# Mixture-of-experts phase: three fp32r products, token rows out of the second product, gates per row

### What is the reference?

```python
def moe(x, Wr, W1, b1, W2, b2):               # x: 2048 x 128
    probs = softmax(x @ Wr.T)                 # 2048 x 8
    top_v, top_i = top_k(probs, 2)
    top_v = top_v / top_v.sum(-1)
    comb = zeros(2048, 8); comb[t, top_i] += top_v
    h = gelu(einsum('td,efd->etf', x, W1) + b1[:, None])     # 512 hidden per expert
    y = einsum('etf,edf->etd', h, W2) + b2[:, None]
    return einsum('etd,te->td', y, comb)

def fire_bias(...):                           # position bias of one attention, 256 x 256 x 16 heads
    h = relu(nd[..., None] * w1[0] + b1)      # 32 hidden per pair of positions
    return einsum('tsw,wh->hts', h, w2) + b2
```

### What does the change do?

In the mixture phase the input XN and the first weights are split into two fp32r parts each, and the first product becomes three fp32r products; GpSimd splits the weights, ScalarE and VectorE the input. The second product has H as stationary operand, 128 tokens at a time, and w2 as moving one, so tokens come out on partitions, and VectorE multiplies by a gate per partition and sums in `acc`. The sums are turned back at the end of the phase, by products with the identity added to b2 times the turned gates. The routing's VectorE chain runs in the same block as expert 0; the barrier between the blocks, the trip of the gates through DRAM and the loops are gone. In the position bias, Relu stands ahead of the copies of the queries and keys on ScalarE.

`exact_product`, which was there already, is three matmuls: high x high, high x low and low x high.

```diff
+            @block.gpsimd
+            def _(pool):
+                for e in range(EXPERTS):
+                    k = e % 2
+                    pool.wait_ge(w1ld[k], e // 2 * 16 + 16)
+                    if e >= 2:
+                        pool.wait_ge(up, (e - 1) * TILES)
+                    nc.gpsimd.tensor_copy(w1h[:, k, :], w1[:, k, :]).then_inc(whd, 1)
+                    pool.wait_ge(whd, e + 1)
+                    nc.gpsimd.tensor_tensor(w1l[:, k, :], w1[:, k, :], w1h[:, k, :].bitcast(FP32),
+                                            ALU.subtract).then_inc(wld, 1)
...
+                def hidden(s, f):
+                    e, c = divmod(s, NC)
+                    if f == 0 and c == 0:
+                        pe.wait_ge(wld, e + 1)
+                    if f == 0 and e == 0:
+                        pe.wait_ge(xld, c + 1)
+                    if s:
+                        pe.wait_ge(gel, (s - 1) * FB + f + 1)
+                    w = slice(f * P, (f + 1) * P)
+                    exact_product(nc, bank[f][:, :], (w1h[:, e % 2, w], w1l[:, e % 2, w]),
+                                  (xh[:, cols(c)], xl[:, cols(c)])).then_inc(up, 1)
+
+                def out(s, q):
+                    e, c = divmod(s, NC)
+                    if q == 0:
+                        pe.wait_ge(gel, (s + 1) * FB)
+                        if c == 0:
+                            pe.wait_ge(w2ld[e % 2], e // 2 * 32 + 32)
+                    if 4 * s + q >= 2:
+                        pe.wait_ge(accd, 4 * s + q - 1)
+                    for f in range(FB):
+                        o = f * CH + q * P
+                        i = nc.tensor.matmul(bank[4 + q % 2][:, 0:P], H[:, s % 2, o:o + P],
+                                             w2[:, e % 2, f * P:(f + 1) * P], start=(f == 0), stop=(f == FB - 1))
+                    i.then_inc(down, 1)
+
+                def turn_gates(half):
+                    pe.wait_ge(combd, 1)
+                    if half:
+                        pe.wait_ge(turnedE, 2)
+                    for q in (2 * half, 2 * half + 1):
+                        for t in range(4 * q, 4 * q + 4):
+                            i = nc.tensor.transpose(bank[6 + q % 2][0:EXPERTS, (t % 4) * P:(t % 4 + 1) * P],
+                                                    comb[:, t, :], ident[:, :])
+                        i.then_inc(turned, 1)
+
+                def turn_sums(c):
+                    pe.wait_ge(accd, (STEPS - NC + c + 1) * 4)
+                    pe.wait_ge(turnedE, 4)
+                    if c >= 2:
+                        pe.wait_ge(added, c - 1)
+                    o = bank[6 + c % 2]
+                    nc.tensor.matmul(o[:, :], b2[:, :], combT[:, cols(c)], start=True, stop=False, skip_group_check=True)
+                    for q in range(4):
+                        i = nc.tensor.matmul(o[:, q * P:(q + 1) * P], acc[:, 4 * c + q, :], ident[:, :],
+                                             start=False, stop=True, skip_group_check=True)
+                    i.then_inc(whole, 1)
...
+                for s in range(STEPS):
+                    for f in range(FB):
+                        hidden(s, f)
+                        if s:
+                            out(s - 1, f)
+                    if s in TURN:
+                        turn_gates(TURN.index(s))
+                    if s >= STEPS - 2:
+                        turn_sums(s - (STEPS - 2))
+                for q in range(4):
+                    out(STEPS - 1, q)
+                turn_sums(2)
+                turn_sums(3)
...
+                def gelus(s):
+                    e, c = divmod(s, NC)
+                    if s >= 2:
+                        act.wait_ge(down, (s - 1) * 4)
+                    if c == 0:
+                        act.wait_ge(w2ld[e % 2], e // 2 * 32 + 32)
+                    for f in range(FB):
+                        act.wait_ge(up, s * FB + f + 1)
+                        nc.scalar.activation(H[:, s % 2, f * CH:(f + 1) * CH], bank[f][:, :], ACT.Gelu,
+                                             bias=b1[:, e % 2, f:f + 1]).then_inc(gel, 1)
+
+                for c in range(NC):
+                    nc.scalar.activation(xh[:, cols(c)], XN[:, cols(c)], ACT.Copy).then_inc(xhd, 1)
...
+                def accumulate(s, q):
+                    e, c = divmod(s, NC)
+                    t = 4 * c + q
+                    o = bank[4 + q % 2][:, 0:P]
+                    dve.wait_ge(down, s * 4 + q + 1)
+                    if e == 0:
+                        nc.vector.tensor_scalar(acc[:, t, :], o, comb[:, t, 0:1], None, ALU.mult).then_inc(accd, 1)
+                    else:
+                        dve.wait_ge(accd, (s - NC) * 4 + q + 1)
+                        nc.vector.scalar_tensor_tensor(out=acc[:, t, :], in0=o, scalar=comb[:, t, e:e + 1],
+                                                       in1=acc[:, t, :], op0=ALU.mult, op1=ALU.add).then_inc(accd, 1)
+
+                def add(c):
+                    m = M[:, cols(c)]
+                    dve.wait_ge(whole, c + 1)
+                    nc.vector.tensor_tensor(m, m, bank[6 + c % 2][:, :], ALU.add).then_inc(added, 1)
...
-                    for w, name in ((w1, "moe_w1"), (w2, "moe_w2"), (bb, "moe_bb")):
-                        sp.dma_start(w[:, par, :], d[name][bass.ds(e, 1), :, :].rearrange("a p n -> (a p) n"))\
-                          .then_inc(w_ld[par], 16)
-                    sp.dma_start(cbc[:, par, :],
-                                 d["comb_scratch"][bass.ds(e, 1), :].to_broadcast([P, NT])).then_inc(cb_ld[par], 16)
...
-                        nc.tensor.matmul(bank[f][:, :], w1[:, par, f * P:(f + 1) * P],
-                                         XN[:, c * CH:(c + 1) * CH], start=True, stop=True).then_inc(up, 1)
...
-                        i = nc.tensor.matmul(bank[4 + c % 2][:, :], w2[:, par, f * P:(f + 1) * P],
-                                             H[:, c % 2, f * CH:(f + 1) * CH], start=(f == 0), stop=(f == FB - 1))
...
-                    nc.vector.scalar_tensor_tensor(out=tmp[:, c % 2, :], in0=bank[4 + c % 2][:, :],
-                                                   scalar=bb[:, par, FB:FB + 1], in1=cbc[:, par, c * CH:(c + 1) * CH],
-                                                   op0=ALU.add, op1=ALU.mult).then_inc(weighed, 1)
...
-                    nc.gpsimd.tensor_tensor(m, m, tmp[:, c % 2, :], ALU.add).then_inc(added, 1)
...
                 for r in range(8):
+                    hidden(r)
                     take_queries(r)
-                    hidden(r)
```

More of the change, by code:

```diff
@@ L167, in moe_phase @@
         w1 = sb("moe_w1", [P, 2, FFN])
+        w1h, w1l = sb("moe_w1h", [P, 2, FFN], FP32R), sb("moe_w1l", [P, 2, FFN], FP32R)
         w2 = sb("moe_w2", [P, 2, FFN])
-        bb = sb("moe_bb", [P, 2, FB + 1])
+        b1 = sb("moe_b1", [P, 2, FB])
+        b2 = sb("moe_b2", [EXPERTS, P])
         wr = sb("moe_wr", [P, EXPERTS])
+        xh, xl = sb("moe_xh", [P, NT], FP32R), sb("moe_xl", [P, NT], FP32R)
         lg = sb("moe_lg", [P, TILES, EXPERTS])
@@ L179, in moe_phase, with cols @@
         combT = sb("moe_combT", [EXPERTS, NT])
-        cbc = sb("moe_cbc", [P, 2, NT])
         H = sb("moe_H", [P, 2, FB * CH])
[L182 to L187, removed]
+        acc = sb("moe_acc", [P, TILES, P])
+        ldr, lgd, dch, expd, combd = [sem("moe_" + n) for n in ("ldr", "lgd", "dch", "expd", "combd")]
+        w1ld, w2ld = [[sem(f"moe_{n}{k}") for k in range(2)] for n in ("w1ld", "w2ld")]
+        xhd, xld, whd, wld = [sem("moe_" + n) for n in ("xhd", "xld", "whd", "wld")]
+        up, gel, down, accd = [sem("moe_" + n) for n in ("up", "gel", "down", "accd")]
+        turned, turnedE, whole, added = [sem("moe_" + n) for n in ("turned", "turnedE", "whole", "added")]
         rank = res["rank"]
         TE = TILES * EXPERTS
+        STEPS = EXPERTS * NC
+        TURN = (5, 8)
         def bc(ap):
             return ap.unsqueeze(2).to_broadcast([P, TILES, EXPERTS])
+        def cols(c):
+            return slice(c * CH, (c + 1) * CH)
         with nc.Block() as block:
@@ L197, in _ @@
                 sp.dma_start(wr[:, :], d["moe_wr"]).then_inc(ldr, 16)
-                sp.wait_ge(combT_e, TILES // 4)
-                sp.dma_start(d["comb_scratch"], combT[:, :]).then_inc(stored, 16)
-                sp.wait_ge(stored, 16)
+                sp.dma_start(b2[:, :], d["moe_b2"]).then_inc(ldr, 16)
+                for e in range(EXPERTS):
+                    k = e % 2
+                    if e >= 2:
+                        sp.wait_ge(wld, e - 1)
+                    sp.dma_start(w1[:, k, :], d["moe_w1"][e, :, :]).then_inc(w1ld[k], 16)
+                    if e >= 2:
+                        sp.wait_ge(down, (e - 1) * TILES)
+                    sp.dma_start(w2[:, k, :], d["moe_w2"][e, :, :]).then_inc(w2ld[k], 16)
+                    sp.dma_start(b1[:, k, :], d["moe_b1"][e, :, :]).then_inc(w2ld[k], 16)
@@ L202, in _ @@
             @block.tensor
```

(80 more changed lines are left out.)

### What does the profiler show before the change?

One profiled execution on the slowest core, in us unless ns is written; L12 is line 12 of the kernel. 1 busy time (PEld: TensorE's weight loads), 2 busy tenths in 40 slices (PEclk: granted clock), 3 DMA queues, 4 the chain that ended last, 5 costly groups with the idle time before them and its releaser, 6 DMA issues. The chain is left out here.

```text
span 4250.1 us, 163943 instructions
## 1 busy us (share of the span) xinstructions
PE 3795.4 (89%) x64208; PEld 2755.8 (65%) x64208; DVE 3413.5 (80%) x6643; ACT 3184.4 (75%) x10371; POOL 2693.3 (63%) x2514
## 2 busy tenths in 40 slices
PE   6975987999999999999995895999999999999996
PEld 3432435777777777777773664777777777777773
DVE  1113118999999999999993786999999999999994
ACT  3443436888888888888883485888888888888884
POOL 0110117787777877778771465777787777777772
PEclk8986998999999999999996797999999999999998
DMA  1100103333333333333330002333334333343331
GB/s 60 60 15 31 60 30 112 114 104 116 102 105 116 105 114 104 103 116 108 113 102 13 1 2 85 118 98 107 116 105 119 96 107 116 101 121 96 110 116 41
DMA packets 549312, 377.94 MB, mean 89 GB/s; under 512 B 32576, under 2 KB 533056, under 8 KB 546240
## 3 DMA queue, kind: packets, MB, share of 16 engines
q1 hardware_dynamic: 548560, 367.57, 28.7%
HBM read 265.37 MB, written 102.11 MB: 86 GB/s over the span
## 5 line engine op out<-in xcount | busy, mean ns | idle before, releaser
L1266 POOL TENSOR_TENSOR lt_t<-lt_t 128x512 f32<-128x512 f32 x768 | 973.2, 1288 | 567.6 <-DVE lt_t L1100 567.6
L1002 ACT ACTIVATE lt_pb<-lt_pb,lt_mx 128x64 f32<-128x64 f32 x3072 | 1023.5, 346 | 0.0
L1272 POOL TENSOR_TENSOR lt_t<-lt_t,lt_rn 128x512 f32<-128x512 f32 x768 | 811.0, 1077 | 117.2 <-DVE lt_rn L1128 115.9
L49 PE MATMUL ps<-lt_wh,lt_xh 128*128 128x512 f32 (+1 forms) x1536 | 581.7, 379 | 148.7 <-DVE lt_t L1100 87.2
L1002 ACT ACTIVATION_READ_ACCUMULATOR lt_pb<-lt_pb,lt_mx 128x1 f32 x3072 | 610.4, 199 | 0.0
L984 ACT ACTIVATE lt_qkT<-ps 128x512 f32<-128x512 f32 x768 | 459.0, 598 | 197.1 <-PE ps L804 197.1
L1111 DVE TENSOR_REDUCE lt_ss<-lt_sq 128x8 f32<-128x512 f32 x768 | 518.7, 675 | 14.3 <-ACT lt_sq L979 10.1
L1100 DVE TENSOR_TENSOR lt_t<-ps,lt_tab 128x512 f32<-128x512 f32 x768 | 523.1, 681 | 2.9
L51 PE MATMUL ps<-lt_wh,lt_xl 128*128 128x512 f32 (+1 forms) x1536 | 524.0, 341 | 0.0
L1106 DVE TENSOR_TENSOR lt_t<-ps,lt_tab 128x512 f32<-128x512 f32 x768 | 521.8, 679 | 2.1 <-PE ps L804 0.8
L50 PE MATMUL ps<-lt_wl,lt_xh 128*128 128x512 f32 (+1 forms) x1536 | 522.5, 340 | 0.0
(11 more groups left out here) (200 smaller groups left out, 7855.9 us busy)
## 6 DMA issues: line engine op xcount, KB each, us to landing
lt_vw<-v_scratch SPq DMA_DIRECT2D x768, 256.0 KB, 3.8
v_scratch<-lt_vv SPq DMA_DIRECT2D x384, 256.0 KB, 2.1
lt_wraw<-in_lt_wqkv SPq DMA_DIRECT2D x56, 384.0 KB, 5.7
moe_cbc<-comb_scratch SPq DMA_DIRECT2D x16, 1024.0 KB, 6.5
moe_w<-in_moe_w SPq DMA_DIRECT2D x32, 256.0 KB, 2.8
lt_wo<-in_lt_wo SPq DMA_DIRECT2D x48, 128.0 KB, 3.8
lt_w<-in_lt_w SPq DMA_DIRECT2D x12, 341.0 KB, 4.5
lt_w<-in_lt_w SPq DMA_DIRECT2D x12, 192.0 KB, 3.6
```

The costliest lines, as they stand in the source:

```text
L49: nc.tensor.matmul(out, lh, rh, start=start, stop=False)
L1002: ins = nc.scalar.activation(p, p, ACT.Exp, bias=mx[:, par, c:c + 1], accum_out=sm[:, par, c:c + 1])
L1266: nc.gpsimd.tensor_tensor(o, o, t2[:, t, :], ALU.add).then_inc(padd[t], 1)
L1272: nc.gpsimd.tensor_tensor(o, o, rn[:, u[1] % 2, 8 * t:8 * t + 8].unsqueeze(2).to_broadcast([P, 8, DH]), ALU.mult).then_inc(qkd[t], 1)
```

### What were the times without the change?

| what | us |
| --- | --- |
| three runs | 4248.48, 4251.32, 4251.93 |
| median | 4251.32 |
| profiled execution: its time | 4251.9 |
| profiled execution: span of the trace | 4250.1 |
| TensorE busy (matmul) | 3795.4 (89%) |
| VectorE busy | 3413.5 (80%) |
| ScalarE busy | 3184.4 (75%) |
| GpSimd busy | 2693.3 (63%) |
| second products of the two phases (L306), first to last start | 61.8 to 611.9 |
| TensorE busy in 200 us of the two phases (400 to 600) | 200.00 |

### What did the forecast say?

The prediction took TensorE's instruction stream to bound the mixture phases. Savings of 36 to 52 us there and 10 to 14 in the position bias, together 46 to 66, gave 4194 us, between 4168 and 4225.

### What happened to the run time?

The edit saved 1.7% of the run time.

The changed kernel takes 4179.51 us, median of 4 runs (4173.54 to 4182.27), against 4251.62 before (4 runs): a ratio of 0.9828 with a 95% interval of 0.9811 to 0.9845, or 72 us less. The profiled execution took 4182.27 us.

A forecast was written before the change was run, and what follows sets the result against it.

The forecast's parts named there:

- That TensorE sets the pace in the mixture phases: Mixture phases: TensorE busy for all 200 us between 400 and 600 us, other engines idle, so its instruction stream counts.
- About 19 us saved at the start of each phase: Start of each mixture phase: gate chain, DRAM trip and barrier leave TensorE's path, saving about 19 us per phase.
- A step (one expert on one chunk of 512 tokens) of 6.35 to 6.6 us: Mixture phases: a step falls from 6.88 us to 6.35 to 6.6, saving 9 to 17 us per phase over 32 steps.
- About 10 us per phase for turning gates and sums and for the tail: End of each mixture phase: turning gates and sums, and a longer tail, cost some 10 us per phase.
- The strongest way to the other side: Second product: 32 unhidden weight loads, 0.19 us each, make a step 8.9 us, ending near 4350 us; slower overall 0.07.
- 10 to 14 us from Relu ahead of the copies in the position bias: Position bias: most of TensorE's 2.06 us wait per round for Relu goes in seven rounds, saving 10 to 14 us.
- the mixture term: Both mixture phases: earlier start and shorter steps less turning and tail, net 18 to 26 us per phase, 36 to 52 for two.

### Why was the forecast right in direction and range, and which term was too small?

The kernel became 72 us faster, from 4251.6 to 4179.5 us, where 4194 was forecast, from 4168 to 4225. By the traces 52 us of it come from the two mixture phases, where TensorE starts its hidden products earlier and makes them in less time, and 20 from the position bias. Three parts make the gain, each taken back by itself: the routing, whose time left TensorE's path (19.5 us in each of the two phases by the traces; with the weights held back until the gates were stored, the kernel took 26.4 us more, for 14 us of later start in each phase); the fp32r products (with one fp32 product in their place it took 43.3 us more); and the order on ScalarE in the position bias, Relu ahead of the copies of queries and keys (with the old order it took 19.4 us more). With all three undone it took 4269.6 us, 18.7 more than before: the second product with token rows out, together with the turning of gates and sums that it needs, is no gain by itself, but a price. What it allows, gates that sit one per partition and are not spread over all of them by way of DRAM, was not measured apart.

- **That TensorE sets the pace in the mixture phases: right.** It is busy for all of 176 us in the middle of a phase, before and after, and the shorter steps showed in full. That the other engines idled is too strong: ScalarE was busy for 80 of the 200 us that the forecast looked at.
- **About 19 us saved at the start of each phase: right,** 19.48 measured from XN written to the first hidden product.
- **A step (one expert on one chunk of 512 tokens) of 6.35 to 6.6 us: right,** 6.37, at the quick end. The forecast took fp32r products 0.24 apart and short records 0.11 apart from stages where they already ran; the rows of the changed kernel have 0.235 and 0.111. Of the 0.50 us saved in a step, the first product gives 0.61 (0.705 against 0.858 for each of four hidden blocks), and the second takes 0.12 back (0.888 against 0.858 a quarter).
- **About 10 us per phase for turning gates and sums and for the tail: right,** 9.6: 0.88 for each half of the gates, 2.14 for each of the two sums that stand within the steps, 3.55 for the tail.
- **The strongest way to the other side, weight loads that pace the second product at their own 0.19 us: did not happen.** The loads are 0.19 us long, but the next one starts 0.11 after the last. A record's length is not its pace. The Trainium skill, in "TensorE: Matmul & The Clock Gate", LDWEIGHTS (loading the stationary operand), puts a load at its number of columns divided by 1.2, in ns, which makes an estimated 107 ns for 128. The pace of 0.111 here agrees with that, the record of 0.19 does not. A matmul record of 128 columns would take about 0.107 by itself too (an estimate: a quarter of the 0.43 for 512), so which of the two sets the 0.111 these runs do not separate.
- **10 to 14 us from Relu ahead of the copies in the position bias: the step that failed; it measured 20.4.** The forecast took the wait of 2.06 us away in most of seven rounds and left all else as long as it was. The idle time of the stage fell by 9.4 us: the eight waits for Relu summed to 16.8 us before and to 7.4 after, since Relu came to wait for VectorE. But TensorE's busy time fell too, from 58.36 to 47.29 us for the same products, with the granted clock up from 0.61 to 0.71 on average. Before, TensorE paused about 2 us ahead of every round's bias products, and ran mostly at the lower of its two levels (1.2 of 2.4 GHz): in the first four rounds 32 records took 7.09, 5.28, 7.09 and 6.49 us. After, the pause ahead of the second round was gone, and the same 32 records took 4.18 and then 3.79 us. With the old order put back, pauses, clock and busy time (58.15) all came back. Three traces with Relu ahead have the stage at 56.7 to 58.1 us, three with it behind at 76.8 to 78.7. The Trainium skill, in "TensorE: Matmul & The Clock Gate", Loop structure matters more than you think, says that the loop nest decides whether the matmuls keep the higher clock. These traces agree (0.61 against 0.71); here the order of instructions on another engine was enough.

So the miss of the central value, 14.5 us, is mostly the position bias (8.4 us above the middle of its term) and the mixture term at its upper end (52 measured, 44 in the middle), less 3.2 us that the other stages, which the change does not touch, took more in the one trace than in the other.

### What carries over to other kernels?

Price a change part by part: here one of the parts was a loss behind three gains, and undoing all three together showed it, at 18.7 us slower than before. Where TensorE pauses for a short wait in every round, look at its granted clock in that stage before pricing the wait: taking it away can be worth more than the idle time it saves (here 20.4 us for 9.4), because the products between the waits can get shorter as well. For the pace of a stream take the distance between the same record in two rounds, not the start of the first record after a change of kind.

### What did the runs show of the hardware that was not expected?

- A record of a matmul can start before its weights are in: the first fp32r product after the short fp32 records starts 0.03 us after its weight load of 0.19 and is 0.48 long, where its fellows are 0.40 and 0.39. Read by starts, it made the product before it look 0.08 us shorter than it was.
- Weight loads of 0.19 us follow each other every 0.111 us, so that with those of the fp32r products they fill 91% of the time, and TensorE lost little by it: 32 records with a load each take 3.55 us, 8 records of four times the columns 3.43. A higher share of loads is no quicker pace by itself: with one fp32 product in place of the three it was 73%, and a step took 7.00 us, longer than the 6.87 at 44% before.
- In the position bias the clock stayed low for most of the stage (0.61 on average) when each round held a pause of about 2 us, and rose in the second round without it. It did not follow the pause in front of each round alone: in the changed kernel a wait of 1.48 us stood ahead of 32 records in 5.18 us, and one of 2.04 us ahead of 16 records in 2.00.
